# One pair of PSUM banks for the scores, a second bank for y and for the auxiliary products, and the row maximum at the head of VectorE's step

**Profile.** The page is one execution under the profiler, slowest core; times in us unless marked ns, Lnnn a source line. Parts: engine busy times, 40 slices in busy tenths (PEclk is TensorE's granted clock), DMA queues, the critical chain, the costliest instruction groups (busy, mean ns, idle before and its releaser), DMA issues.

```text
span 285.3 us, 4528 instructions
## 1 busy us (share of the span) xinstructions
PE 278.7 (98%) x1585; PEld 236.5 (83%) x1585; DVE 231.4 (81%) x449; ACT 185.6 (65%) x345; POOL 68.9 (24%) x83
## 2 busy tenths in 40 slices
PE   8989999999999999999999999999999999999995
PEld 7867888888888787888888888888888888888894
DVE  2879977898788999978788899978688687868962
ACT  3699577857876755756576656575575666576541
POOL 1938114713337040250202002410100101000000
PEclk9999999999999999999999999999999999999999
DMA  6202223110010202001000020120301112011212
GB/s 170 51 2 65 41 38 45 37 24 15 0 37 3 34 8 31 7 3 37 0 28 11 0 38 3 37 41 0 74 2 37 38 18 58 0 39 37 49 35 67
DMA packets 12614, 8.98 MB, mean 31 GB/s; under 512 B 2672, under 2 KB 11632, under 8 KB 12592
## 3 DMA queue, kind: packets, MB, share of 16 engines
q0 software_dynamic: 1680, 3.96, 7.9%
q1 hardware_dynamic: 10480, 4.66, 6.4%
q10 hardware_dynamic: 432, 0.07, 0.1%
HBM read 6.56 MB, written 2.13 MB: 30 GB/s over the span
## 4 chain that ended last, share of the span: by engine, by line
PE 86%; DVE 6%; ACT 5%; issue 1%; DVEq 0%; ACTq 0%
PE y L1014 28%; PE scores L971 26%; PE pT L989 17%; PE aux L934 4%; PE aux L918 3%; ACT probs L597 2%; DVE nscores L794 2%; PE aux L913 2%; PE aux L850 1%; PE scores L939 1%; PE scores L1014 1%; DVE pT_lo L808 1%; ACT pT_hi L591 1%; PE aux L844 1%; DVE q_lo L654 1%
## 5 line engine op out<-in xcount | busy, mean ns | idle before, releaser
L794 DVE TENSOR_SCALAR_CACHE_REDUCE nscores<-scores,c_all 128x1024 f32<-128x1024 f32 x64 | 82.0, 1281 | 21.1 <-PE scores L971 20.4
L808 DVE TENSOR_TENSOR pT_lo<-pT,pT_hi 128x512 fp32r<-128x512 f32 x128 | 82.0, 682 | 7.0 <-ACT pT_hi L591 6.9
L591 ACT ACTIVATE pT_hi<-pT 128x512 fp32r<-128x512 f32 x128 | 69.2, 595 | 21.5 <-PE pT L989 20.8
L597 ACT ACTIVATE probs<-nscores,neg_max 128x1024 f32<-128x1024 f32 x64 | 74.0, 1155 | 4.8 <-DVE nscores L794 4.7
L989 PE MATMUL pT<-ident,probs 128*128 128x128 f32 x512 | 66.9, 273 | 1.3 <-DVE pT_lo L808 1.3
L989 PEld LDWEIGHTS pT<-ident,probs 128*128 128x128 f32 x512 | 58.9, 142 | 6.9 <-issue 2.3
L1014 PE MATMUL y<-pT_hi,v_hi 128*128 128x512 f32 (+1 forms) x128 | 54.6, 427 | 0.7 <-DVE r_lo L738 0.7
L971 PE MATMUL scores<-r_hi,q_hi 128*128 128x512 f32 x128 | 51.7, 404 | 0.0
L971 PE MATMUL scores<-r_lo,q_hi 128*128 128x512 f32 x128 | 50.6, 396 | 0.0
L971 PE MATMUL scores<-r_hi,q_lo 128*128 128x512 f32 x128 | 50.2, 393 | 0.0
L1014 PE MATMUL y<-pT_lo,v_hi 128*128 128x512 f32 (+1 forms) x128 | 49.4, 386 | 0.0
(11 more groups left out here) (168 smaller groups left out, 291.0 us busy)
## 6 DMA issues: line engine op xcount, KB each, us to landing
inv_all<-inv_rows POOLq DMA_DIRECT2D x15, 256.0 KB, 4.5
x_in<-in_x_dram SPq DMA_DIRECT2D x8, 256.0 KB, 4.3
out_dram<-o_tok SPq DMA_DIRECT2D x7, 256.0 KB, 2.4
out_dram<-o_tok SPq DMA_DIRECT2D x2, 128.0 KB, 1.8
inv_rows<-inv_sum POOLq DMA_DIRECT2D x15, 2.0 KB, 9.5
w_in<-in_L_conv_w_qkv_dram SPq DMA_DIRECT2D x1, 192.0 KB, 3.3
w_in<-in_L_conv_wq_dram ACTq DMA_DIRECT2D x1, 64.0 KB, 2.9
w_in<-in_L_conv_wk_dram SPq DMA_DIRECT2D x1, 64.0 KB, 3.1
```

The costliest lines, as they stand in the source:

```text
L591: nc.scalar.activation(pT_hi[g % 2][:, PER * half:PER * (half + 1), P * q:P * (q + 1)], pT[half][:], ACT.Copy).then_inc(pT_hi_ready[half], 1)
L597: nc.scalar.activation(probs[n % PBUFS][:], nscores[n % 2][:], ACT.Exp, scale=-1.0, bias=neg_max[:, n:n + 1], accum_out=row_sum[:, n:n + 1 ...
L794: nc.vector.tensor_scalar(nscores[n % 2][:], scores[n % 2][:], c_all[:, n:n + 1], None, ALU.subtract, ALU.min, accum_out=neg_max[:, n:n + ...
L808: nc.vector.tensor_tensor(pT_lo[g % 2][:, rows, cols], pT[half][:], pT_hi[g % 2][:, rows, cols].bitcast(F32), ALU.subtract).then_inc(pT_lo ...
```

**Starting point.**

- median of three runs: 287.2 us
- profiled execution, its time and its span: 287.01 us, 285.3 us
- TensorE (PE) busy: 278.7 us (98% of the span)
- VectorE (DVE) busy: 231.4 us (81%)
- ScalarE (ACT) busy: 185.6 us (65%)
- chain that ended last, by engine: PE 86%, DVE 6%, ACT 5%
- nscores (L794), 64 times: 1281 ns each; idle ahead of them 21.1 us, 20.4 us of it for scores
- pT_lo (L808), 128 times: 682 ns each

**Task.**

```python
# layer 0, per image; factor = 128 ** -0.5
q, k, v = x @ wq + bq, x @ wk + bk, x @ wv + bv
p = softmax(q @ k.T * factor)            # 1024 x 1024
x = (p @ v) @ wp + bp + x
# layer 1, per image
h = group_norm(x, gamma, beta)           # 32 groups of 4 channels
q, v, k = split(h @ w_qkv + b_qkv, 3)
p = softmax(scale * (q @ k.T))
out = (p @ v) @ w_out + b_out + x
```

**Change tried.** The scores lose their second buffer, and the scores of tile n now wait for nscores of tile n-1. The two banks that come free give y a second bank, taken in turn by the groups, and the auxiliary products a second one, also taken in turn. In VectorE's step, nscores moves ahead of the end of a group (split_group, finish_group). The last group's sums lie in a y bank instead of the scores' bank.

```diff
-    bank_of = dict.fromkeys(aux_number, "aux")
-    bank_of |= {("xT", 0, 0): "pT0", ("xT", 0, 1): "pT1", ("M", 0, 0): "y", ("u", 0, 0): "scores1", ("q", 0, 1): "pT0",
-                ("q", 0, 2): "y", ("xT", 1, 1): "y"}
+    bank_of = {("xT", 0, 0): "pT0", ("xT", 0, 1): "pT1", ("M", 0, 0): "y0", ("u", 0, 0): "y1", ("q", 0, 1): "pT0"}
+    bank_of |= {use: f"aux{i % 2}" for i, use in enumerate(use for use in aux_number if use not in bank_of)}
...
-        scores = [ps(f"scores{i}", [P, N]) for i in range(2)]
+        scores = ps("scores", [P, N])
         pT = [ps(f"pT{i}", [P, PER, P]) for i in range(2)]
-        y = ps("y", [P, COLS])
-        aux = ps("aux", [P, PER, P])
...
+        y = [ps(f"y{i}", [P, PER, P]) for i in range(2)]
+        aux = [ps(f"aux{i}", [P, PER, P]) for i in range(2)]
...
-            return scores[0][:, :w] if g == len(groups) - 1 else y[:, :w]
+            return y[g % 2][:, :, :].rearrange("p a b -> p (a b)")[:, :w]
...
             for n in range(END):
+                if n < SLOTS:
+                    dve.wait_ge(scores_ready, n + 1)
+                    dve.wait_ge(c_ready, row_terms(n))
+                    if n >= 2:
+                        dve.wait_ge(exp_ready, n - 1)
+                    nc.vector.tensor_scalar(nscores[n % 2][:], scores[:], c_all[:, n:n + 1], None,
+                                            ALU.subtract, ALU.min, accum_out=neg_max[:, n:n + 1]
+                                            ).then_inc(max_ready, 1)
                 if n == TILES:
...
                     (split_group if group_at[n] < FIRST_GROUPS else finish_group)(group_at[n])
-                if n < SLOTS:
-                    dve.wait_ge(scores_ready, n + 1)
-                    dve.wait_ge(c_ready, row_terms(n))
-                    if n >= 2:
-                        dve.wait_ge(exp_ready, n - 1)
-                    nc.vector.tensor_scalar(nscores[n % 2][:], scores[n % 2][:], c_all[:, n:n + 1], None,
-                                            ALU.subtract, ALU.min, accum_out=neg_max[:, n:n + 1]
-                                            ).then_inc(max_ready, 1)
                 if measured < FIRST_GROUPS:
                     measure_group(measured)
...
-                    if n >= 2:
-                        pe.wait_ge(max_ready, n - 1)
+                    if n >= 1:
+                        pe.wait_ge(max_ready, n)
...
-                        if g == 0:
-                            pe.wait_ge(*freed(in_bank["y"][-1]))
-                        elif g <= FIRST_GROUPS:
-                            pe.wait_ge(y_split, g)
-                        elif g < len(groups) - 1:
-                            pe.wait_ge(*scaled(g - 1))
+                        if g < 2:
+                            pe.wait_ge(*freed(in_bank[f"y{g}"][-1]))
+                        elif g < FIRST_GROUPS + 2:
+                            pe.wait_ge(y_split, g - 1)
+                        else:
+                            pe.wait_ge(*scaled(g - 2))
```

More of the change, by code:

```diff
@@ L254, in two_layers_of_attention @@
         o_tok = [sb(f"o_tok{i}", [P, PER, P]) for i in range(2)]
-        scores = [ps(f"scores{i}", [P, N]) for i in range(2)]
+        scores = ps("scores", [P, N])
         pT = [ps(f"pT{i}", [P, PER, P]) for i in range(2)]
-        y = ps("y", [P, COLS])
-        aux = ps("aux", [P, PER, P])
-        banks = {"aux": aux[:, :, :], "pT0": pT[0][:, :, :], "pT1": pT[1][:, :, :],
-                 "y": y[:].rearrange("p (a b) -> p a b", b=P),
-                 "scores1": scores[1][:, :COLS].rearrange("p (a b) -> p a b", b=P)}
+        y = [ps(f"y{i}", [P, PER, P]) for i in range(2)]
+        aux = [ps(f"aux{i}", [P, PER, P]) for i in range(2)]
+        banks = {f"{name}{i}": two[i][:, :, :] for name, two in (("aux", aux), ("pT", pT), ("y", y)) for i in range(2)}
         def bank(use):
@@ L938, in _ @@
             for _ in range(WARM_UP):
-                nc.tensor.matmul(scores[0][:, :P], warm[:], warm[:], start=True, stop=True)
+                nc.tensor.matmul(scores[:, :P], warm[:], warm[:], start=True, stop=True)
             pe.wait_ge(ident_ready, 1)
@@ L970, in _ @@
                             pe.wait_ge(*keys_ready(s, c)[0])
-                        last = nc.tensor.matmul(scores[n % 2][:, cols], term[0][:, tile], term[1][:, cols],
+                        last = nc.tensor.matmul(scores[:, cols], term[0][:, tile], term[1][:, cols],
                                                 start=term is hi_hi, stop=term is (lo_hi if n == 0 else hi_lo))
```

**Predicted.** TensorE was taken to bound the kernel wherever the pipeline is full. Sum: 287.2 + 2.6 (first steps) + 2 (layer 0 groups) - 1 (second banks) = 290.8 us, range 288.4 to 293.5 us.

**After the run.** Run time went up by 4.4%.

The changed kernel takes 299.56 us (median of four runs, 299.25 to 301.1) against 287.35 us for the kernel before (median of four runs): a ratio of 1.0438, with a 95% interval of 1.0421 to 1.0454. That is 4.4% slower, over three times the forecast loss and outside the range. The profiled execution of the changed kernel has a span of 297.5 us, where the kernel before had 285.3 us.

What follows compares the result with a forecast made beforehand.

Steps and rivals of the forecast that it cites:

- the term for the end of the layer 0 groups: Eight layer 0 groups: their end comes after nscores, pT_lo over 1 us later, transposes wait; 0.3 us each, about 2 us.
- The first steps: First six steps, without y product: bare loop of scores and nscores, estimated 2.95 us a step; 2.6 us lost by tile 6.
- the forecast gain of 1 us from a second y and a second auxiliary bank: Whole run: the second banks take away only small TensorE waits, since TensorE is busy wherever the pipeline is full; 1 us gained.
- The strongest way to the other side: First steps lose only about 1 us, freed banks remove some 3 us of small TensorE gaps; 285.2 us; faster 0.08.

**Why the prediction was wrong.**

The direction was right and both losses were named; the size was 3.6 us forecast (290.8 us) against 12.2 us measured (299.56 against 287.35 us). The step that failed is the term for the end of the layer 0 groups: about 2 us forecast, 9 us measured.

**The main cause: normed and r of eight layer 0 groups came behind nscores, and that costs 9 us on the new banks.** With only these two instructions put ahead of nscores again, everything else as changed, the kernel takes 290.41 us instead of 299.56 us. With nscores moved back behind all the ends of groups it takes 290.83 us, 0.4 us away. So the remaining 3 us belong to the banks and 9 us to the order. The prediction had named this effect and given it 0.3 us a group, without a working for that number, and about 2 us in all (eight times 0.3 is 2.4); it measured some 1.1 us a group. The runs show three things that made it larger:

- The prediction had pT_lo land "over 1 us" later. VectorE had done normed while the scores were still being made; in the step behind the first group's last product it began 0.22 us after their first matmul. Behind nscores it starts at 2.81 us, 2.6 us later. In that step pT_lo starts 2.1 us later (6.41 us instead of 4.33 us after the first matmul of the scores), and TensorE stands 1.38 us for it before the transposes.
- The prediction followed VectorE alone. In ScalarE's list the copy r_hi, which waits for r, stands ahead of pT_hi; ScalarE's waits for r rose from 8.0 us to 24.2 us in all. With r_hi moved behind pT_hi, and VectorE's order as changed, the kernel takes 296.25 us, 3.3 us less.
- The prediction did not see that the later r would meet GpSimd's subtraction of the transposed x. In two of the eight steps, the one above among them, r took 1.70 us instead of 0.75 us; with GpSimd held until r was done it took 0.75 us again and the kernel 298.0 us, 1.6 us less.

These last two overlap with the first, and the rest was not divided further: a part is VectorE itself, which has r and the statistics to do before pT_lo, and a part TensorE's wait for the statistics that the group norm needs (2.5 us in the changed kernel, 0.3 us before).

**The first steps: right mechanism, too small a size.** The forecast was 2.6 us lost by step 6, because scores, nscores and the next scores follow each other bare while there is no y product between. It was 3.5 us: the loop took 3.0 to 3.1 us instead of 2.95 us, and once 3.5 us, as VectorE was at pT_lo when the scores were ready. The forecast that nothing behind gives it back held: with the banks alone changed, the extra time is 4.1 us at step 6 and 4.2 us at the last step, against the same steps before.

**Of the forecast gain of 1 us from a second y and a second auxiliary bank nothing was left.** With VectorE's order of before, the banks changed alone bring 0.8 us at one place, where TensorE had waited 0.66 us for the only y bank. One step further 1.0 us is lost again, because the scores, with one pair of banks, wait 0.79 us for nscores; the prediction had looked for that wait in the first steps only. The second banks matter much more under the new order: with nscores at the head and the banks of before, the kernel takes 317.39 us, because y and the auxiliary products wait for the late reads of their only bank. The strongest way to the other side, 3 us of hidden gaps that the banks would close, is refuted by the kernel with the banks alone: it is 1.2% slower than before, not faster.

**What to carry to other kernels.**

Before an instruction is moved to the head of an in-order engine's step, look at what it pushes back and whether that work had been filling the very wait that the moved instruction brings along: here normed had filled the wait for the scores, and came 2.6 us later once nscores stood ahead of it. The total of the idle time does not tell what that costs: ahead of nscores it rose from 21.1 to 36.8 us, but with normed and r put back it was still 33.0 us, and the kernel 9 us faster. Then follow the pushed result through every list in which someone waits for it with other work behind, and look at what it will now run beside. A second bank can give back only the waits for the bank that the trace shows, here one of 0.66 us under the old order, and the banks taken for it may bring a wait elsewhere.

**What the runs showed of the hardware.**

VectorE's r, with two SBUF inputs of 128x512 fp32, took 0.75 us alone and 1.70 us when GpSimd's subtraction of 128x512 had begun 0.14 us earlier; it ended 0.55 us after GpSimd did. The Trainium skill, "SBUF — State Buffer", section "Who interferes with whom", says that a VectorE instruction with two SBUF inputs contends with a GpSimd instruction that reads SBUF. The trace agrees, with r nearly 1 us longer and back at 0.75 us once GpSimd was held.

In one kernel a wait of TensorE was followed by a lower clock. With nscores at the head and the banks of before, TensorE stood idle for 2.0 us for a bank, and soon after it resumed its granted clock fell from 1.00 to 0.50, that is from 2.4 to 1.2 GHz. Busy time by stretch of that kernel:

```profile
48.40:50.30 1.90, 0.00 (x0) 0.00 (x0) 1.90 (x3) 0.00 (x0) 0.00 (x0) 1.00 0.05 19
50.30:52.00 1.70, 1.65 (x13) 1.65 (x14) 1.45 (x2) 0.92 (x2) 0.00 (x0) 0.89 0.00 0
52.00:54.40 2.40, 2.40 (x7) 1.81 (x7) 1.06 (x2) 2.40 (x5) 1.28 (x1) 0.50 0.00 0
```

At that clock a matmul of 512 columns began every 0.43 us instead of every 0.23 us:

```profile
53.07 0.63 PE L1014 MATMUL y<-pT_hi,v_hi 128*128 128x512 f32 x1
...
53.50 0.63 PE L1014 MATMUL y<-pT_hi,v_lo 128*128 128x512 f32 x1
```

This happened three times in that kernel, after waits of 1.99, 1.58 and 1.99 us. Its mean granted clock was 0.984 over a span of 316.3 us, which makes an estimated 5 us of its 30 us. The wait alone does not decide it: after two other waits of 1.99 us in the same kernel, and one of 1.59 us in the changed kernel, the clock stayed at 1.00. What else decides is not shown here. In the changed kernel the mean clock was 1.000 in three of four runs, the profiled one among them, so its 12 us do not come from there; in the fourth it was 0.994, at 301.1 us.
